# Quantised cross attention: softmax totals and integer clips on GpSimd, two V roundings on VectorE, weights turned three row tiles later from four buffers

### What is the reference?

```python
def _fq(x, delta, zp, n_bits):
    xi = round(x / delta) + zp
    xq = jnp.clip(xi, 0.0, 2.0 ** n_bits - 1.0)
    return (xq - zp) * delta

def _attn(x, ctx, wq, wk, wv, wo, bo, dq, dk, dv, dw):
    q, k, v = x @ wq, ctx @ wk, ctx @ wv                  # split into 16 heads of 8
    sim = jnp.einsum('bhid,bhjd->bhij', _fq(q, dq, 128.0, 8), _fq(k, dk, 128.0, 8)) * SCALE
    attn = jax.nn.softmax(sim, axis=-1)
    out = jnp.einsum('bhij,bhjd->bhid', _fq(attn, dw, 0.0, 8), _fq(v, dv, 128.0, 8))
    return out @ wo + bo
```

### Which lines change?

The totals of the two sums go from VectorE to GpSimd. Both clips of a piece go to GpSimd, as one pass of min and max on the rounded fp32 value and one that takes the rounding constant off; VectorE's pass is gone. The roundings of V pieces 1 and 2 (the last two of a batch) go from ScalarE to VectorE. `e` and `ph` have four buffers in place of two, VectorE makes the weights of a row tile one row tile later, and TensorE turns them three row tiles after their scores. The six projections sit in row tiles 0, 1, 2, 4, 5, 6, and the twelve weighing steps in row tiles 4 and 6.

```diff
@@ -1759,17 +1759,22 @@
         pair = lambda name, shape, d=F32: [sb(f"{name}{p}", shape, d) for p in range(2)]
         W = NK + 4
         HALF = NK // 2
-        WEIGH = [0, 2, 5, 7, 9, NJ]
+        PROJECT = (0, 1, 2, 4, 5, 6)
+        WEIGH = {4: (0, 6), 6: (6, NJ)}
+        TURN_LAG = 3
+        E_BUFFERS = 4
+        ON_VECTOR = (4, 5)
+        USED_BACK = [4 if t >= E_BUFFERS else NT if t == 3 else 3 for t in range(NT)]
         ct = pair("ct", [128, NK])
         ki = pair("ki", [128, NK], BF16)
         vi = pair("vi", [KP, NJ, D], BF16)
         rounded = pair("rounded", [128, 512])
-        clipped = pair("clipped", [128, 512], BF16)
+        clamped = pair("clamped", [128, 512])
         qb = pair("qb", [128, HQ], BF16)
-        e = pair("e", [128, NK])
-        ph = pair("ph", [128, W], F16)
-        half = sb("half", [128, 2, 2])
-        total, inv = sb("total", [128, 1]), sb("inv", [128, 1])
+        e = [sb(f"e{t}", [128, NK]) for t in range(E_BUFFERS)]
+        ph = [sb(f"ph{t}", [128, W], F16) for t in range(E_BUFFERS)]
+        half = sb("half", [128, NT, 2])
+        total, inv = sb("total", [128, NT]), sb("inv", [128, NT])
         pt = pair("pt", [KP, NJ, HQ], BF16)
         masked = sb("masked", [128, 4, NQ])
         sp_ = ps("sp", [128, 4, BANK])
@@ -1777,11 +1782,11 @@
         op = ps("op", [128, BANK])
         pp = ps("pp", [128, BANK])
         ctx_loaded = [sem(f"ctx_loaded{p}") for p in range(2)]
-        names = ("set_once", "proj_done", "proj_rounded", "proj_clipped", "proj_ready", "q_spread",
-                 "s_done", "exped", "summed", "inverted", "p_ready", "p_turned", "p_copied", "weighed", "o_masked",
+        names = ("set_once", "proj_done", "proj_rounded", "proj_clamped", "proj_ready", "q_spread",
+                 "s_done", "exped", "totalled", "inverted", "p_ready", "p_turned", "p_copied", "weighed", "o_masked",
                  "o_out")
-        (set_once, proj_done, proj_rounded, proj_clipped, proj_ready, q_spread,
-         s_done, exped, summed, inverted, p_ready, p_turned, p_copied, weighed, o_masked,
+        (set_once, proj_done, proj_rounded, proj_clamped, proj_ready, q_spread,
+         s_done, exped, totalled, inverted, p_ready, p_turned, p_copied, weighed, o_masked,
          o_out) = (sem(s) for s in names)
         beat = sem("beat")
 
@@ -1797,35 +1802,50 @@
 
             @block.gpsimd
             def _(pool):
-                for p in range(2):
-                    pool.memset(ph[p][:, NK:W], 0.0).then_inc(set_once, 1)
+                for t in range(E_BUFFERS):
+                    pool.memset(ph[t][:, NK:W], 0.0).then_inc(set_once, 1)
+
+                def clip(n, p, k, live):
+
+                    i = 6 * n + k
+                    rows, width = (128, 500) if k < 3 else (KP, 512)
+                    if k >= 2 or live(1):
+                        pool.wait_ge(proj_ready, i - 1)
+                    wait_apart(pool, proj_rounded, i + 1, beat)
+                    pool.tensor_scalar(clamped[k % 2][0:rows, 0:width], rounded[k % 2][0:rows, 0:width],
+                                       ROUND + 127.0, ROUND - 128.0, ALU.min, ALU.max).then_inc(proj_clamped, 1)
+                    if k < 3 and live(2):
+                        pool.wait_ge(s_done, 2 * NT * (n - 1))
+                    if k >= 3 and live(2):
+                        pool.wait_ge(weighed, NJ * (n - 2) + 4 * (k - 2))
+                    wait_apart(pool, proj_clamped, i + 1, beat)
+                    out = (ki[p][:, 500 * k:500 * k + 500] if k < 3 else
+                           vi[p][:, 4 * (k - 3):4 * (k - 3) + 4, :].rearrange("p j c -> p (j c)"))
+                    pool.tensor_scalar(out, clamped[k % 2][0:rows, 0:width], -ROUND, 1.0, ALU.add, ALU.mult
+                                       ).then_inc(proj_ready, 1)
 
                 def step(n, p, live):
-                    if live(2):
-                        pool.wait_ge(s_done, 2 * NT * (n - 1))
-                    pool.tensor_tensor(qb[p][:, :].rearrange("p (h q) -> p h q", h=H),
-                                       m.qi[:, tokens(n)].rearrange("p (o q) -> p o q", o=1)
-                                       .to_broadcast([128, H, NQ]),
-                                       m.mask_head[:, :].rearrange("p (h o) -> p h o", o=1)
-                                       .to_broadcast([128, H, NQ]), ALU.mult).then_inc(q_spread, 1)
-                    for t in range(6):
-
-                        i = 6 * n + t
-                        rows, width = (128, 500) if t < 3 else (KP, 512)
-                        if t >= 3 and live(2):
-                            pool.wait_ge(weighed, NJ * (n - 2) + 4 * (t - 2))
-                        if t < 3 and live(2):
+                    if live(0):
+                        if live(2):
                             pool.wait_ge(s_done, 2 * NT * (n - 1))
-                        wait_apart(pool, proj_clipped, i + 1, beat)
-                        out = (ki[p][:, 500 * t:500 * t + 500] if t < 3 else
-                               vi[p][:, 4 * (t - 3):4 * (t - 3) + 4, :].rearrange("p j c -> p (j c)"))
-                        pool.tensor_scalar(out, clipped[t % 2][0:rows, 0:width], -128.0, None, ALU.max
-                                           ).then_inc(proj_ready, 1)
-                sweep(pool, step, 0)
+                        pool.tensor_tensor(qb[p][:, :].rearrange("p (h q) -> p h q", h=H),
+                                           m.qi[:, tokens(n)].rearrange("p (o q) -> p o q", o=1)
+                                           .to_broadcast([128, H, NQ]),
+                                           m.mask_head[:, :].rearrange("p (h o) -> p h o", o=1)
+                                           .to_broadcast([128, H, NQ]), ALU.mult).then_inc(q_spread, 1)
+                    for t in range(NT):
+                        if live(1):
+                            i = NT * (n - 1) + t
+                            wait_apart(pool, exped, 2 * i + 2, beat)
+                            pool.tensor_scalar(total[:, t:t + 1], half[:, t, 0:1], half[:, t, 1:2], m.delta[:, 7:8],
+                                               ALU.add, ALU.mult).then_inc(totalled, 1)
+                        if live(0) and t in PROJECT:
+                            clip(n, p, PROJECT.index(t), live)
+                sweep(pool, step, 1)
 
             @block.tensor
             def _(pe):
-                pe.wait_ge(set_once, 2)
+                pe.wait_ge(set_once, E_BUFFERS)
 
                 def project(n, p, k, live):
                     if k == 0:
@@ -1856,14 +1876,13 @@
 
                 def turn(a, p, t, h, first):
 
-                    r = (NT * p + t) % 2
                     if h == 0:
                         pe.wait_ge(p_ready, NT * a + t + 1)
                     if not (first and t == 0):
                         pe.wait_ge(p_copied, 2 * (NT * a + t) + h - 1)
                     for k in range(6):
                         j = 6 * h + k
-                        last = pe.transpose(tp[:, h, 128 * k:128 * k + 128], ph[r][:, KP * j:KP * j + 128],
+                        last = pe.transpose(tp[:, h, 128 * k:128 * k + 128], ph[t % E_BUFFERS][:, KP * j:KP * j + 128],
                                             m.ident_h[:, :])
                     last.then_inc(p_turned, 1)
 
@@ -1884,14 +1903,14 @@
                         for h in range(2):
                             if live(1):
                                 score(n - 1, 1 - p, t, h, not live(2))
-                            if t < 2 and live(2):
-                                turn(n - 2, p, NT - 2 + t, h, False)
-                            if t >= 2 and live(1):
-                                turn(n - 1, 1 - p, t - 2, h, not live(2))
-                        if live(0) and t < 6:
-                            project(n, p, t, live)
-                        if 2 <= t and live(2):
-                            for j in range(WEIGH[t - 2], WEIGH[t - 1]):
+                            if t < TURN_LAG and live(2):
+                                turn(n - 2, p, NT - TURN_LAG + t, h, False)
+                            if t >= TURN_LAG and live(1):
+                                turn(n - 1, 1 - p, t - TURN_LAG, h, not live(2))
+                        if live(0) and t in PROJECT:
+                            project(n, p, PROJECT.index(t), live)
+                        if t in WEIGH and live(2):
+                            for j in range(*WEIGH[t]):
                                 weigh(n - 2, p, j, not live(3))
                 sweep(pe, step, 2)
 
@@ -1900,28 +1919,30 @@
                 def step(n, p, live):
                     for t in range(NT):
                         if live(1):
-                            a, r = n - 1, (NT * (1 - p) + t) % 2
-                            if t >= 2 or live(2):
-                                act.wait_ge(p_ready, NT * a + t - 1)
+                            i = NT * (n - 1) + t
```

(97 more changed lines are left out.)

### What did one profiled run look like?

The page is one execution under the profiler, slowest core; times in us unless marked ns, Lnnn a source line. Parts: engine busy times, 40 slices in busy tenths (PEclk is TensorE's granted clock), DMA queues, the critical chain, the costliest instruction groups (busy, mean ns, idle before and its releaser), DMA issues. The chain is left out here.

```text
span 2361.1 us, 58647 instructions
## 1 busy us (share of the span) xinstructions
PE 1944.1 (82%) x20005; PEld 1289.1 (55%) x20005; DVE 1692.9 (72%) x3300; ACT 1365.7 (58%) x2415; POOL 965.9 (41%) x763
## 2 busy tenths in 40 slices
PE   4888676699999999999788875446888889888888
PEld 4878243266666666666435552223555555555553
DVE  4999496666666666666322347994999999999984
ACT  2454243366666666666333333224988888888863
POOL 2332151444544454444000003322776676666630
PEclk7999798799999999999888895557999999999989
DMA  7776000223333333333049940001111111101100
GB/s 198 243 245 215 5 1 0 79 80 93 90 92 84 92 90 91 85 92 77 1 140 288 280 128 0 0 0 40 41 40 39 39 39 39 38 27 39 39 1 16
DMA packets 64285, 190.36 MB, mean 81 GB/s; under 512 B 19886, under 2 KB 27294, under 8 KB 64222
## 3 DMA queue, kind: packets, MB, share of 16 engines
q1 hardware_dynamic: 59614, 164.95, 24.9%
q0 software_dynamic: 4608, 24.58, 2.7%
HBM read 127.13 MB, written 25.49 MB: 65 GB/s over the span
## 5 line engine op out<-in xcount | busy, mean ns | idle before, releaser
L1284 DVE TENSOR_REDUCE c_part<-c_mxp 128x1 f32<-128x500 f32 x672 | 428.6, 677 | 211.8 <-PE c_mxp L1164 211.6
L1232 ACT ACTIVATE c_e<-c_stp 125x896 f32<-125x896 f32 x384 | 349.3, 917 | 167.5 <-PE c_stp L1178 166.2
L1908 ACT ACTIVATE c_e<-c_sp,alpha 128x750 f32<-128x750 f32 x448 | 392.8, 882 | 23.1 <-PE c_sp L1852 20.8
L1866 PE MATMUL c_tp<-ident_h,c_ph 128*128 128x128 f16 x2688 | 229.4, 223 | 73.2 <-DVE c_pt L1928 71.2
L1866 PEld LDWEIGHTS c_tp<-ident_h,c_ph 128*128 128x128 f16 x2688 | 179.9, 100 | 168.2 <-DVE c_pt L1928 114.3
L1164 PE MATMUL c_mxp<-c_kh,c_qb 128*128 128x500 f16 x672 | 254.5, 381 | 7.1 <-DVE c_part L1284 3.7
L1822 POOL TENSOR_SCALAR c_ki<-c_clipped 128x500 bf16<-128x500 bf16 x96 | 193.0, 2010 | 150.2 <-DVE c_clipped L1939 140.9
L1928 DVE TENSOR_SCALAR c_pt<-c_tp 125x768 bf16<-125x768 f16 x448 | 246.1, 550 | 4.8 <-issue 2.7
L1972 DVE TENSOR_SCALAR c_ph<-c_e,c_inv 128x1500 f16<-128x1500 f32 x224 | 223.4, 997 | 4.3
L1852 PE MATMUL c_sp<-c_ki,c_qb 128*128 128x375 bf16 x896 | 223.0, 331 | 1.4 <-ACT c_e L1908 1.4
L1822 POOL TENSOR_SCALAR c_vi<-c_clipped 125x512 bf16<-125x512 bf16 x96 | 196.2, 2044 | 60.3 <-DVE c_clipped L1939 59.0
(11 more groups left out here) (275 smaller groups left out, 3652.6 us busy)
## 6 DMA issues: line engine op xcount, KB each, us to landing
c_ct<-ctx_turned SPq DMA_DIRECT2D x64, 750.0 KB
ctx_turned<-l_ct POOLq DMA_DIRECT2D x32, 750.0 KB, 4.2
c_ks<-c_kh SPq DMA_DIRECT2D x256, 93.8 KB
f_ct<-ctx_turned SPq DMA_DIRECT2D x32, 750.0 KB
l_cn<-in_ctx SPq DMA_DIRECT2D x32, 672.0 KB
f_cn<-in_ctx SPq DMA_DIRECT2D x32, 672.0 KB
c_ks<-c_kl SPq DMA_DIRECT2D x128, 93.8 KB
l_cn<-in_ctx SPq DMA_DIRECT2D x32, 78.0 KB
```

The costliest lines, as they stand in the source:

```text
L1232: act.activation(e[:, j % (2 * GROUP), :].rearrange("p (a c) -> p a c", a=2), stp[0:KP, 2 * (j % 2):2 * (j % 2) + 2, 0:448], ACT.Exp, scal ...
L1284: dve.reduce_max(part[:, s // 3, s % 3:s % 3 + 1], mxp[:, (PIECES * p + s) % 2, 0:500], axis=AX.X).then_inc(piece_max, 1)
L1866: last = pe.transpose(tp[:, h, 128 * k:128 * k + 128], ph[r][:, KP * j:KP * j + 128], m.ident_h[:, :])
L1908: act.activation(e[r][:, HALF * h:HALF * h + HALF].rearrange("p (k c) -> p k c", k=2), sp_[:, 2 * h:2 * h + 2, 0:375], ACT.Exp, scale=m.al ...
```

### What were the times without the change?

| what | value |
|---|---|
| time, median of 3 runs | 2368.3 us (2367.77 to 2369.36) |
| profiled execution, its own time | 2363.04 us |
| span of its profile | 2361.1 us |
| PE / DVE / ACT / POOL busy, 1900 to 2000 us | 88.60 / 92.36 / 83.08 / 67.31 us of 100 |
| granted TensorE clock there | 0.97 |
| DVE in the stage: two sums to a total, reciprocal | 383 ns, 152 ns, 224 of each |
| DVE: top clip of a piece | 442 ns (K), 413 ns (V), 96 of each |
| DVE: mask and sum of the output, once a batch | 384 ns, 532 ns |
| DVE: largest fp32 reduction out of PSUM, 128x500 | 677 ns |
| ACT: exp of a half, rounding of a piece | 882 ns, 773 ns |

### What happened to the run time?

Run time went down by 2.5%.

| | before | after |
|---|---|---|
| median | 2368.0 us (2363.7 to 2369.4) | 2307.5 us (2305.6 to 2313.4) |
| ratio, 95% interval | | 0.9752 (0.973 to 0.9773) |
| span of the profiled execution | 2361.1 us | 2311.7 us |
| stage, first spreading of q to the last sum of the output | 675.3 us | 614.3 us |

The gain is 60.5 us, and the stage gives all of it: 61.0 us. (In the profiled execution after, the earlier stages, which the change leaves alone, ended 12 us later than in the one before, so its span shows less.)

What follows compares the result with a forecast made beforehand. TensorE and VectorE, both close to 17.5 us a batch and coupled through two PSUM halves, were to bound it at 18.1 us, from 20.4; 31 x 2.3 = 71 us saved gives 2297 us, range 2274 to 2326.

Steps and rivals of the forecast that it cites:

- The change acts on the 3 us a batch lost around the batch boundary: Batch boundary: of 20.4 us a batch, about 3 us are lost while VectorE and TensorE wait; the change acts on that.
- A shorter VectorE list shortens the batch: VectorE, each batch: loses seven totals and six top clips, about 5 us, gains two roundings, leaving 17 to 18 us.
- With four buffers and a turn one tile later, a late copy no longer stops TensorE at once: TensorE in the stage: the extra buffers and later turn let it continue past a late VectorE copy; no separate size given.
- GpSimd's passes near 0.6 us and its list near 11 us: GpSimd, each batch: twelve new clip passes, priced from a 0.61 us pass, with spreading and totals stay near 11 us.
- the strongest way to a slower kernel: GpSimd's new passes cost 2.01 us each, about 26 us a batch with the spreading, near 2540 us; slower at 0.06.
- The two roundings at 0.65 us each: VectorE, each batch: two PSUM roundings gained, estimated at 0.65 us each from a 677 ns reduction of similar size.
- Seven weights of 1.0: VectorE, each batch: it keeps seven weights passes, taken at 1.0 us each.
- the 1.37 us of a total beside the spreading: Batch boundary: VectorE's total stands 1.37 us beside GpSimd's spreading of q, counted in the 3 us loss.
- VectorE near 17.5 us: VectorE, each batch: its remaining instructions with the roundings make 17 to 18 us, close to 17.5 us like TensorE.

### Why was the prediction right, and where its sum was off?

The forecast was 2297 us, from 20.4 to 18.1 us a batch; measured were 2307.5 us and 18.54 us. The main cause of the gain of 60.5 us is VectorE's shorter list, which makes its copies come in time for TensorE, together with the buffers and the lag that let it run behind: with the old work put back the kernel took 2365.6 us, with the old buffers and lag 2497.0 us, against 2307.5 us with both changed. Step by step:

**The change acts on the 3 us a batch lost around the batch boundary: right.** TensorE's waits for VectorE's copies fell from 2.27 to 0.59 us a batch. Its work fell from 18.13 to 17.36 us, as it is no longer slowed there, and other waits came to it, 0.36 us for exps and 0.23 us for roundings. That is the whole 1.85 us by which the batch got shorter.

**A shorter VectorE list shortens the batch: right where the structure lets it.** In five kernels (before, old work in the new structure, totals back, changed, spreading cut short) VectorE's busy time a batch runs from 19.4 down to 16.4 us and the batch from 20.5 down to 17.9 us, 0.8 to 1.4 us above it. With the two roundings back on ScalarE the list fell to 15.24 us and the batch only to 18.09: there TensorE, busy for 17.30 us, is the limit. With the old work put back and the new structure kept (four buffers, weights made a row tile later and turned three later) the kernel took 2365.6 us, as much as before. With the totals alone put back it took 2343.7 us, so moving them is worth 36 us. Moving the clips and the roundings together is the rest, 22 us; the roundings by themselves cost 11 to 14 us (2293.4 us with them back on ScalarE, an interval that just meets that of the changed kernel). That leaves some 30 to 36 us for the clips. This last figure is a difference and no run of its own, and the parts need not add up.

**"With four buffers and a turn one tile later, a late copy no longer stops TensorE at once": not true by itself.** With the old work in the new structure TensorE waited for copies 2.42 us a batch, as before, and the time was the same. But with the moved work the structure is needed. With clips and roundings moved and the totals on VectorE, the kernel took 2409.3 us in the old structure (two buffers, weights made in their own row tile, turned two later) and 2343.7 us in the new one. With the totals on GpSimd as well, the old structure took 2497.0 us, 129 us more than before: VectorE stood 4.5 us a batch before reciprocals whose total GpSimd adds in the same row tile, where the later weights leave 1.06 us. What of the structure does it, the buffers, the lag of the turn, the weights made a tile later or the new places of projections and weighing, was not taken apart.

**GpSimd's passes near 0.6 us and its list near 11 us: the first right for an undisturbed pass, the second too low.** The new passes took 0.60 us undisturbed. But the second pass of a K piece, which often starts behind a weights pass, took 1.23 us on average, the first of a V piece 0.83 and a total 0.51 us, and GpSimd was busy for 15.1 of the 18.54 us of a batch. The 2.01 us of the old pass, from which the strongest way to a slower kernel was made (2540 us), hold such a delay too: in the first batch of the stage, with no weights pass beside it, it took 1.45 us. The section "Engine selection" of the Trainium skill's GPSIMD Engine Reference puts GpSimd's passes over one input at roughly line rate; the new passes agree with it (500 columns in 0.60 us), the old ones, at 1.45 us undisturbed, do not. Old and new differ in the type read and in the number of operations; which of them it is was not separated.

**The two roundings at 0.65 us each: 0.74 us**, 0.2 us a batch more.

**"Seven weights of 1.0": 1.176 us on average, 1.2 us a batch more.** Most of it is the one that stands beside GpSimd's spreading of q and takes 2.17 us; their median is 0.992 us. The prediction took the 1.37 us of a total beside the spreading for a loss that leaves with the total, but it went over to the next VectorE instruction that comes there. With the spreading cut to 1 of 56 columns the kernel took 2283.5 us, so the spreading, with its hold and its place in GpSimd's list, costs 24 us. The section "Key points" of the GPSIMD Engine Reference in the Trainium skill says that GpSimd shares its SBUF interfaces with VectorE, in contention with VectorE instructions "in a 2-port perf mode or with two SBUF inputs". For two inputs the trace agrees: the total, which reads two tensors, went from 0.22 to 1.37 us. The weights pass reads one tensor, and went from 0.99 to 2.17 us. That it is of the other kind is inferred from its rate alone, 1500 fp32 columns out of SBUF in 0.99 us against 512 out of PSUM in 0.74 us.

**VectorE near 17.5 us: 17.27 us, by luck.** The prediction added the instructions end to end; neighbours overlap by 0.07 us, and over some 32 of them that is 2.2 us a batch too much. The weights and the roundings were 1.4 us too little.

**Where the sum was off: 0.6 us a batch for waits.** VectorE's idle time was 1.27 us, of which 1.06 us is the wait for totals from GpSimd, a wait with no term in the sum. For TensorE it was 1.18 us. These waits, less the 0.2 us by which 17.5 was too much, are the 0.44 us by which the batch missed 18.1, 14 us in 31 batches. The two ends of the stage, which the sum left out, gave nearly 4 us back, which leaves the 10 us by which the forecast was too low.

**The granted clock**, which the forecast left out, went from 0.97 to 1.00. Before, TensorE waited 1.30 and 0.92 us for copies at the batch boundary, and behind that the granted clock was 0.52 for 3 us, near the lower of its two levels, 1.2 in place of 2.4 GHz: a K projection took 1.98 us in place of 1.06. After, the wait there is 0.44 us, the clock stays full and the projections take 1.06 us. It is a part of the loss at the boundary and no small one: of the 58 us between the changed kernel and the one with the old work in the new structure, up to 26 us (an estimate) are VectorE's waits of 0.83 us a batch for a TensorE slowed in this way. It was not tested alone.

### What carries over to other kernels?

Price an engine's list by what it holds in one round of the loop, and then look who else is on it: here five kernels kept 0.8 to 1.4 us above VectorE's busy time, until TensorE became the limit. Work handed to another engine adds a round trip. The totals on GpSimd in place of VectorE gained 36 us where they were needed a row tile later (2307.5 against 2343.7 us), and cost 88 us where they were needed in the same one (2497.0 against 2409.3 us). A hold that shows on a small instruction does not leave with that instruction: it takes the next one in its place, and a long pass there may lose as much.

### What did the runs show of the hardware?

- A GpSimd pass over two tensors (1.69 us) holds a VectorE pass over 1500 fp32 columns that starts behind it until it ends: 2.17 and 2.47 us in place of 0.99, each ending 0.79 us after the GpSimd pass. Where the VectorE pass started 0.05 us ahead, it took its 0.99 us and GpSimd's took 2.49 us. Whichever starts first goes through, and the other pays.
- The same holds in the small: the changed kernel's second pass of a K piece, started 0.26 us behind a weights pass, took 1.20 us in place of 0.60; that of a V piece, started 0.26 us ahead of one, took its 0.62 us, and the weights pass took 1.16 us. The clip pass of the kernel before took 1.45 us with no weights pass beside it and 2.03 us started 0.27 us behind one.
- A GpSimd addition of a 128x1 column takes 0.34 us undisturbed, and the VectorE reciprocal that waits for it starts 0.37 us after its start: here the hand-over itself is nearly free. What costs is the place in GpSimd's list and what VectorE is doing then (0.51 us on average; 1.02 us in the one behind the spreading, still beside the held weights pass).
